# A graph layer and a routed expert layer: GpSimd's power ahead of its sum, TensorE's groups reordered, wide tables in pieces

**Trace summary.** The page is one execution under the profiler, slowest core; times in us unless marked ns, Lnnn a source line. Parts: engine busy times, 40 slices in busy tenths (PEclk is TensorE's granted clock), DMA queues, the critical chain, the costliest instruction groups (busy, mean ns, idle before and its releaser), DMA issues.

```text
span 723.9 us, 24994 instructions
## 1 busy us (share of the span) xinstructions
PE 639.9 (88%) x9162; PEld 599.1 (83%) x9162; DVE 575.6 (80%) x1791; ACT 530.8 (73%) x947; POOL 476.5 (66%) x437
## 2 busy tenths in 40 slices
PE   3778777777946849999999999999999999999996
PEld 3667777776413639999999999999999999999996
DVE  5699999997679977777777777777777777777774
ACT  3787878887665937777777777777777777777773
POOL 8998888888110065676767777676767676676753
PEclk9899999999966579999999999999999999999999
DMA  4355555558209511111112111111111111112210
GB/s 152 96 166 152 158 149 156 153 152 245 61 1 12 5 39 36 47 48 47 47 46 51 44 48 45 46 45 47 49 45 47 47 48 44 49 47 48 36 18 1
DMA packets 55296, 50.13 MB, mean 69 GB/s; under 512 B 23824, under 2 KB 40358, under 8 KB 55190
## 3 DMA queue, kind: packets, MB, share of 16 engines
q1 hardware_dynamic: 44626, 29.63, 18.8%
q0 software_dynamic: 9920, 18.90, 11.1%
q10 hardware_dynamic: 644, 0.12, 0.1%
HBM read 31.57 MB, written 18.81 MB: 70 GB/s over the span
## 4 chain that ended last, share of the span: by engine, by line
PE 71%; DVE 11%; issue 7%; ACT 7%; POOL 2%; DMA 1%; DVEq 0%; POOLq 0%; ACTq 0%
PE banks L835 59%; PE banks L804 3%; PE banks L842 2%; DVE stats L913 2%; ACT xd L587 2%; DVE stats L895 2%; ACT relu L600 2%; PE banks L700 1%; ACT x1T L607 1%; DVE mv L919 1%; PE banks L758 1%; PE banks L714 1%; PE banks L752 1%; PE banks L769 1%; DMA gnn_b_col<-in_gnn_b 1%
## 5 line engine op out<-in xcount | busy, mean ns | idle before, releaser
L1181 DVE TENSOR_TENSOR hid_l<-banks,hid_h 128x1024 f16<-128x1024 f32 x155 | 189.9, 1225 | 93.8 <-ACT banks L679 93.8
L835 PE MATMUL banks<-xh,wts 128*128 128x128 f16 x2480 | 234.7, 220 | 2.7 <-DVE xl L1147 2.7
L677 ACT ACTIVATE hid_h<-banks 128x1024 f16<-128x1024 f32 x155 | 158.7, 1024 | 104.5 <-PE banks L835 104.5
L835 PE MATMUL banks<-wts,hid_h 128*128 x2480 | 233.0, 219 | 0.0
L835 PE MATMUL banks<-wts,hid_l 128*128 x1240 | 223.7, 219 | 0.0
L532 POOL DMA_INDIRECT out<-result,list_i x155 | 157.1, 1014 | 100.6 <-DVE result L1158 100.3
L835 PE MATMUL banks<-xl,wts 128*128 128x128 f16 x1240 | 217.2, 220 | 0.0
L524 POOL DMA_INDIRECT tile_row<-token_rows,list_i x155 | 160.3, 1034 | 83.7 <-issue 83.7
L835 PEld LDWEIGHTS banks<-xh,wts 128*128 x2480 | 198.1, 98 | 3.2 <-DVE xl L1147 3.2
L835 PEld LDWEIGHTS banks<-wts,hid_h 128*128 128x128 f16 x2480 | 190.7, 98 | 1.8
L679 ACT ACTIVATE banks<-banks 128x1024 f32<-128x1024 f32 x155 | 156.2, 1008 | 4.9
(11 more groups left out here) (198 smaller groups left out, 899.5 us busy)
## 6 DMA issues: line engine op xcount, KB each, us to landing
x_in<-in_x SPq DMA_DIRECT2D x32, 256.0 KB, 3.1
adj_in<-in_adj SPq DMA_DIRECT2D x32, 256.0 KB, 3.4
token_rows<-x SPq DMA_DIRECT2D x32, 256.0 KB, 3.3
tile_row<-token_rows,list_i POOLq DMA_INDIRECT x155, 2.7
out<-result,list_i POOLq DMA_INDIRECT x155, 2.3
w_f<-in_w SPq DMA_DIRECT2D x2, 1024.0 KB, 7.2
token_rows<-scales SPq DMA_DIRECT2D x1, 256.0 KB, 25.3
gnn_w_in<-in_gnn_w ACTq DMA_DIRECT2D x1, 64.0 KB, 3.1
```

What stands on the lines that cost most here:

```text
L677: act.activation(hid_h[:, u % 3], z, ACT.Gelu, scale=1.0 / WSCALE).then_inc(hh_ok, 1)
L835: last = pe.matmul(out, stationary, moving, start=start, stop=stop)
L1181: dve.tensor_tensor(hid_l[:, u % 3], z_u, hid_h[:, u % 3], ALU.subtract).then_inc(hl_ok, 1)
```

**Timings so far.**

- time, median of 3 runs: 726.94 us (725.79 to 727.55)
- profiled execution: its time, its span: 725.62 us, 723.9 us
- busy over the span: PE, DVE, ACT, POOL: 88%, 80%, 73%, 66%
- graph loop, 110 to 141 us: PE, DVE, ACT, POOL busy: 24.05, 29.12, 24.97, 25.28 of 31 us
- drain, 170 to 200 us: PE, DVE, ACT, POOL busy: 26.35, 20.19, 19.43, 11.05 of 30 us
- first part of the routing, 200 to 212 us: 2.83, 8.13, 7.92, 0.00 of 12 us
- rest of the routing, 212 to 255 us: 32.77, 39.11, 30.21, 4.70 of 43 us
- experts, 255 to 724 us: 453.63, 361.34, 343.69, 317.40 of 469 us
- granted PE clock in 20 to 170, 200 to 212, 212 to 255 us: 0.98, 0.72, 0.60

**Reference program.**

```python
def layernorm(x): return (x - mean(x)) / sqrt(var(x) + 1e-5)

def gnn(x, adj, W, b):
    d = power(sum(adj, -1), -0.5)                     # 0 where infinite
    norm_adj = adj * d[:, :, None] * d[:, None, :]
    return relu(norm_adj @ (x @ W.T + b))

def ffn(x):
    top_p, top_idx = top_k(softmax(x @ Wr + br), 2)
    weights = top_p / top_p.sum(-1)
    xn = layernorm(x)
    y[e] = gelu((xn * ln_g[e] + ln_b[e]) @ W1[e] + b1[e]) @ W2[e] + b2[e]
    return sum of weights * y[top_idx]

x = x + gnn(layernorm(x), adj, W, b)
x = x + ffn(layernorm(x))
```

**Modification.** POOL makes the power ahead of the residual sum; PE's groups of a step go adjT, GNN, aggregation, logits, turn; ACT copies `aggT` ahead of `x1T`; two parts more of the first half's top-two run in the drain; ACT's first wide table is made in six pieces between the weight halves and the second behind the exponential; two subtractions of weights move behind the one-hot; PSUM banks of the weight products change.

```diff
-        W1_BANK, W1_FREED = (0, 1, 2, 3, 0, 1, 2, 3), (0, 0, 0, 0, 1, 2, 3, 4)
+        W1_BANK, W1_FREED = (0, 1, 2, 3, 2, 3, 0, 1), (0, 0, 0, 0, 3, 4, 1, 2)
...
             def step(t):                                    # POOL
-                if t.active[SUM]:
-                    u, m, r = t.unit(SUM)
-                    ge(pool, relu_ok, u + 1)
-                    ge(pool, rows_st[r], 16 * m)
-                    ge(pool, x1T_ps, u - RING_A + 1)
-                    pool.tensor_tensor(x1[:, r], x_in[:, r], relu[:, r % 2], ALU.add).then_inc(x1_ok, 1)
                 if t.active[STAT1] or t.active[STAT2]:
                     u, m, r = t.unit(0)
...
                     pool.tensor_tensor(y[:, r % 2, cols], z[:, r % 2, cols], neg_half[:, cols],
                                        ALU.pow).then_inc(y_ok, 1)
+                if t.active[SUM]:
+                    u, m, r = t.unit(SUM)
+                    ge(pool, relu_ok, u + 1)
+                    ge(pool, rows_st[r], 16 * m)
+                    ge(pool, x1T_ps, u - RING_A + 1)
+                    pool.tensor_tensor(x1[:, r], x_in[:, r], relu[:, r % 2], ALU.add).then_inc(x1_ok, 1)
...
             def step(t):                                    # ACT: the XD group (aggT) moves ahead of TURN (x1T)
...
-            for k in range(UNITS + TURN - W_STEP, E):
+            act.wait_ge(consts, CONSTS)
+            first = UNITS + TURN - W_STEP
+            for k in range(first, E):
                 halves(k)
-            act.wait_ge(consts, CONSTS)
-            act.activation(iota_q[:, :, :], pair_no[:, :].unsqueeze(2).to_broadcast([P, PAIRS, B]),
-                           ACT.Copy).then_inc(wide_ok, 1)
-            act.activation(graph_before[:, :, :], later[:, :].unsqueeze(2).to_broadcast([P, B, PAIRS]),
-                           ACT.Copy).then_inc(wide_ok, 1)
+                some = slice((k - first) * PAIRS // (E - first), (k - first + 1) * PAIRS // (E - first))
+                last = act.activation(iota_q[:, some, :],
+                                      pair_no[:, some].unsqueeze(2).to_broadcast([P, some.stop - some.start, B]), ACT.Copy)
+            last.then_inc(wide_ok, 1)
             halves(E)
             act.wait_ge(gap_ok, 1)
             act.activation(sm["e"][:, :], sm["t1"][:, :], ACT.Exp).then_inc(exp_ok, 1)
+            act.activation(graph_before[:, :, :], later[:, :].unsqueeze(2).to_broadcast([P, B, PAIRS]),
+                           ACT.Copy).then_inc(wide_ok, 1)
...
             def step(t):                                    # PE: TURN from first to last, LOGITS behind XD
...
             for n in range(1, 7):
+                if n == 4:
+                    pe.wait_ge(w1l_ok, E)
                 inside_graph(n)
...
-                if k < 3:
-                    top_two(0, k)
+                top_two(0, k)
...
             low_of_w1(0)
-            top_two(0, 3)
             low_of_w1(1)
-            top_two(0, 4)
...
             top_two(1, 4)
-            low_of_w1(6)
-            low_of_w1(7)
...
             dve.reciprocal(s["w1"], s["t2"]).then_inc(share_ok, 1)
+            low_of_w1(6)
+            low_of_w1(7)
             dve.wait_ge(total_ps, 1)
```

More of the change, by code:

```diff
@@ L602, in step @@
                     last.then_inc(relu_ok, 1)
+                if t.active[XD]:
+                    u, m, r = t.unit(XD)
+                    ge(act, agg_ps, u + 1)
+                    ge(act, gnn_ps, u - 1)
+                    act.activation(aggT[:, r % 2], bank[2][:, :], ACT.Copy).then_inc(agg_ok, 1)
                 if t.active[TURN]:
@@ L607, in step @@
                     act.activation(x1T[:, r % 2], bank[3][:, :], ACT.Copy).then_inc(x1T_ok, 1)
[L608 to L612, removed]
                 if isinstance(t.i, int) and t.unit(0)[0] == 2:
@@ L694, in step @@
             def step(t):
[L695 to L701, removed]
                 if t.active[0]:
@@ L708, in step @@
                     last.then_inc(adjT_ps, 1)
[L709 to L716, removed]
                 if t.active[GNN]:
@@ L735, in step @@
                     last.then_inc(agg_ps, 1)
+                if t.active[LOGITS]:
+                    u, m, r = t.unit(LOGITS)
+                    ge(pe, x1T_ok, u + 1)
+                    ge(pe, lg_ok, u - 1)
+                    for c in range(GPU):
+                        last = pe.matmul(bank[6 + r % 2][:, c * LW:(c + 1) * LW],
+                                         x1T[:, r % 2, c * P:(c + 1) * P], wr_sb[:, :], start=True, stop=True)
+                    last.then_inc(lg_ps, 1)
+                if t.active[TURN]:
+                    u, m, r = t.unit(TURN)
+                    ge(pe, x1_ok, u + 1)
+                    ge(pe, x1T_ok, u)
+                    for c in range(GPU):
+                        last = pe.transpose(bank[3][:, c * P:(c + 1) * P], x1[:, r, c], ident[:, :])
+                    last.then_inc(x1T_ps, 1)
                 if isinstance(t.i, int) and t.unit(0)[0] >= W_STEP:
```

**Outcome.** New time over old: 1.1128, so slower.

The changed kernel takes 809.12 us (median of 4 runs, 806.12 to 810.19) against 726.65 us before: a ratio of 1.1128, 95% interval 1.1095 to 1.1161. The profiled execution took 810.19 us, its span is 807.0 us.

A forecast was written before the change was run, and what follows sets the result against it. The prediction took one closed chain (z, power, sum, stats2) through POOL and DVE to bound the loop, 8.1 us a unit in place of 5.1: 726.9 + 84 (loop) + 3 (start, drain) - 7 (routing) = 807 us, range 790 to 826.

The forecast's parts named there:

- the ring z, power, sum, stats2, z: Graph loop: the swap makes z, power, sum and stats2 one chain, 8.1 us a unit in place of 5.1.
- Its small terms: Graph loop, parts of the 8.1 us: sum 1.30 us, stats2 to the end of z 3.64 us, handovers about 0.25 us.
- TensorE's reordering "off this chain": Graph loop: PE's new group order lies off the chain z, power, sum, stats2, z; it was given no cost.
- The forecast of 84 us for the loop: Graph loop: 28 steps with both halves each take 3.0 us longer, 84 us more.
- The start and the drain of the loop: Both ends of the graph loop: the start and the drain, with a shorter power in the same order, may add 3 us.
- The gain behind the loop: Routing after the loop: table pieces, later order and top-two parts moved into idle time give back 5 to 8 us, taken as 7.

**Why the prediction came out right, and where it was wrong.**

**Main cause.** The kernel went from 726.65 to 809.12 us because the graph loop went from 5.10 to 8.24 us a unit of four graphs: the change closed two chains through DVE, which works in order. With the power ahead of the sum, DVE's next norm of x1 waits for a sum that waits for the power, which waits for DVE's z. With the logits behind the aggregation on TensorE, DVE's scaling of the logits waits for logits that wait for an aggregation that waits for DVE's own xs of the step before. In the kernel with all other changes and neither chain (the sum ahead of the power, the logits scaled one step later) the time was 718.35 us; with the logits chain alone 794.22 us, with the sum chain alone 798.27 us, with both (the changed kernel) 809.12 us. So either half loses 76 to 80 us, and the second adds only 11 to 15 us more: chains side by side do not add; the longer one sets the pace. With the logits chain alone single units, behind the first, took from 6.85 to 9.11 us, with the sum chain alone 7.6 to 8.3 us, so either can be the longer one in a given unit; that fits what the second still adds.

**The swap on POOL: right in mechanism, a little long.** The prediction read the ring z, power, sum, stats2, z from the code and from rows of the kernel before, at 8.1 us a unit. By itself the ring takes 7.85 us a unit (with the swap alone on the kernel before: 803.26 us). Its small terms were each a little too large: in a unit of 7.89 us of the kernel with the sum chain alone, DVE's part, stats2 up to the end of z, took 3.53 us (151.93 to 155.46) and not 3.64, the handovers 0.18 us and not 0.25, the sum 1.26 us and not 1.30.

**TensorE's reordering "off this chain": the step that failed.** The prediction gave the new order of TensorE's groups no cost, as it lies off the chain through the sum. It does, but it closes a second one. The prediction asked only whether the moved groups lay on the chain that it had found, and not what each group now stands behind, and who waits for it. With the sum put back ahead of the power the kernel still took 794.22 us; with one step of slack for the scaling of the logits added, 718.35 us. In the changed kernel this chain is worth 10.9 us (809.12 against 798.27 us with that slack). Part of its length is TensorE's clock: at a granted clock of 1.00 a unit of this chain took 7.07 us, where the mean was 7.97 us. The four runs of the kernel with this chain alone fit: 789.79 and 790.35 us at a mean clock of 0.917 and 0.926, but 798.10 and 799.39 us at 0.904 and 0.902. By an estimate from the two unit times the lower clock made up to 27 x 0.90 = 24 us of what the logits chain cost alone.

**Why the total fitted all the same.** The forecast of 84 us for the loop (28 units at 3.0 us) met 84.9 us, but as 27 x (7.85 - 5.10) = 74 us for the sum chain and 27 x (8.24 - 7.85) = 10.5 us for what the logits add. The 10 us by which the sum chain was taken too long stood in for the chain that was missed: the fit of the total came partly by chance. The start and the drain of the loop, taken as 3 us, cost 5.2 us: 1.0 us ahead of the first full power, and 40.40 - 36.15 = 4.25 us between the last one and the one-hot, beside the kernel with the changes behind the loop alone.

**The gain behind the loop: about right.** Taken as 7 us (5 to 8), it is 8.1 us when it is made alone (718.97 against 727.11 us). In the changed kernel only 3.2 us of it are seen between the last full power and the one-hot, since the drain has the new order too and takes the 4.25 us longer.

**What stays open.** Only the wait of the logits was given slack; the logits put back ahead of the aggregation, with the turn left last, was not tried. The share of the lower clock in the logits chain is an estimate, and no run held the clock.

**What to carry to other kernels.**

In a pipeline of in-order engines, a group that moves later waits behind all that now stands in front of it, and so may everyone who waits for it: for each moved group, list what it now waits behind and who waits for it in the next step, and follow that around until it returns to the same engine. A ring that closes within one step adds up all its operations, even if every engine is half idle. One step of slack for the reader (a later stage number) cut each ring here without touching the order, and it is a small edit that tests whether the ring is there.

**What the runs showed of the hardware.**

TensorE's granted clock fell with the longer unit: in 20 to 160 us from 0.98 before to 0.75 after, though the program has the same 9162 matmuls. The windows view (us of stretch, busy us and count of PE, PEld, DVE, ACT, POOL, then granted clock, DMA share, GB/s) of the changed kernel for this stretch and for two short ones, and the aggregation (L721) and logits (L729) of two units in its timeline:

```profile
20.00:160.00 140.00, 92.06 (x528) 88.26 (x527) 64.75 (x450) 76.31 (x201) 76.55 (x62) 0.75 0.30 91
183.10:185.00 1.90, 1.90 (x12) 1.90 (x11) 0.87 (x4) 0.60 (x1) 0.40 (x1) 0.50 0.18 55
190.90:192.00 1.10, 1.10 (x12) 1.10 (x12) 0.03 (x1) 0.98 (x3) 1.04 (x1) 1.00 0.00 0
```

```profile
181.61 1.72 PE L721 MATMUL banks<-adjT,xd 128*128 128x128 f32 x8 [2.43 <-ACT xd L587]
...
183.12 1.87 PE L729 MATMUL banks<-wr_sb,x1T 128*128 128x104 f32 x8
...
189.94 1.16 PE L721 MATMUL banks<-adjT,xd 128*128 128x128 f32 x8 [2.90 <-ACT xd L587]
...
190.94 1.04 PE L729 MATMUL banks<-wr_sb,x1T 128*128 128x104 f32 x8
```

The eight logits matmuls took 1.87 us in one unit, at a granted clock of 0.50, and 1.04 us in the next, at 1.00: the array moves between its two levels, 1.2 and 2.4 GHz, within the loop. TensorE had sat idle for 2.43 us ahead of the slower aggregation and for 2.90 us ahead of the faster one, so the idle time just ahead does not tell the level by itself. Those matmuls lie on the logits chain, and a slower unit lengthens it. The Trainium skill, page "TensorE: Matmul & The Clock Gate", section "What's actually happening", says that the array has a half and a full rate and that recent activity picks it; the rows agree on the two rates, and do not show by themselves what picks one. With the norm of x1 and the scaling of the logits one step later and the order kept (723.46 us) the granted clock in 20 to 160 us was 0.98 again.

Beside POOL's two operations DVE's small ones fare differently. In the kernel before, the one that makes dinv from two tiles began at 140.64 us beside the sum and lasted 1.23 us, to 141.87 us; the sum ended at 141.86 us. In the changed kernel DVE's xs, which also reads two tiles, took 0.16 us beside the power:

```profile
187.79 2.91 POOL L480 TENSOR_TENSOR y<-z,neg_half 128x16 f32<-128x16 f32 x1 [4.29 <-DVE z L936]
...
187.97 0.16 DVE L956 TENSOR_TENSOR xs<-y,dinv 128x4 f32<-128x4 f32 x1
```

The Trainium skill, page "SBUF — State Buffer", section "Who interferes with whom", says that a DVE instruction with two SBUF inputs contends with a GpSimd instruction that reads SBUF: the sum agrees, the power (128x16, 2.91 us) does not show it. Nor is the second input shown to be the reason: in another unit before, an operation that reads one tile lasted as long beside the sum.

```profile
43.61 1.28 POOL L479 TENSOR_TENSOR x<-x_in,relu 128x512 f32<-128x512 f32 x1
...
43.67 1.25 DVE L931 TENSOR_SCALAR z<-mv 128x4 f32<-128x4 f32 x1
```
